# Self-attention of a perceiver layer: weights handed over transposed and split by GpSimd, scores and value products as four tiles of the array, output projection in f32r

## The edit

The host hands over the four attention weights transposed and the q and k biases as columns. GpSimd makes high and low parts of each weight, half a weight at a time (a copy and a subtraction of 128x1024): q and k at the end of the cross-attention, between its splits of the values; v and o at the start of the self-attention. Their place is that of the context's high and low parts. The weight transposes, qz and its memset, and GpSimd's copies of K and V slices go. A head's score product uses 32 rows of the array and its value product 32 columns. Probability and transposed tiles have two buffers, DVE copies one transposed bank of three, and the value products are turned out as high and low parts (one 128x256 copy on ACT, one subtraction on DVE). The output projection is three f32r products; that of the first batch is issued within the last step. The loops over steps are unrolled.

```diff
+def weight_part(pool, prob, w_hi, w_lo, w, half, hi_ok, lo_ok, count):
+    k = KC // RT
+    raw = prob[:, half, w * k * D:(w + 1) * k * D].rearrange("p (c n) -> p c n", c=k)
+    at = slice(half * k, (half + 1) * k)
+    pool.tensor_copy(w_hi[:, w, at, :], raw).then_inc(hi_ok, 1)
+    pool.wait_ge(hi_ok, count)
+    pool.tensor_tensor(w_lo[:, w, at, :], raw, w_hi[:, w, at, :].bitcast(F32), ALU.subtract).then_inc(lo_ok, 1)
...
 # cross, GpSimd, last group
             for n in range(SB - 1):
                 values_low(u, n + 1)
-                if n == 3:
+                if n == 2:
                     output_low(u)
+                if n >= 3:
+                    w, half = (n - 3) // 2, (n - 3) % 2
+                    pool.wait_ge(s["mask_ld"], (B * 2 + (w + 1) * RT) * 16)
+                    pool.wait_ge(s["ring_full"], LAST - 2 * QT)
+                    weight_part(pool, prob, w_hi, w_lo, w, half, s["aw_hi"], s["aw_lo"], n - 2)
...
 # selfattn, GpSimd
-            nc.gpsimd.memset(qz[:, :, :, :], 0.0).then_inc(c, 1)
...
+            pool.wait_ge(s["xn_ready"], 1)
+            for i in range(2 * 2):
+                w, half = 2 + i // 2, i % 2
+                if i == 2:
+                    pool.wait_ge(s["wo_ld"], RT * 16)
+                weight_part(pool, prob, w_hi, w_lo, w, half, s["w_hi"], s["w_lo"], i + 1)
...
 # selfattn, DVE
+            for n in range(N):
+                if n < N - 1:
+                    scores(n + 1, 0)
+                inverse(n, 1)
+                if n < N - 1:
+                    scores(n + 1, 1)
+                    inverse(n + 1, 0)
+                turned(n)
+                if n:
+                    output_low(n - 1)
...
 # selfattn, TensorE
-            for i in range(2 * KC):
-                weight(i)
...
-                    pe.matmul(s_ps[it][k][:, :], ks[it][:, :], qz[:, bass.ds(n, 1), hs, 0:(it + 1) * P].rearrange("p o h j -> p (o h) j"),
+                for h in range(HC):
+                    rows = slice(h * HW, (h + 1) * HW)
+                    pe.matmul(s_ps(h, it), kT[rows, c, tokens(n, it)], qT[rows, c, b * TQ:b * TQ + (it + 1) * P],
                               start=True, stop=True).then_inc(s["s_ps"], 1)
...
-                    m = pe.matmul(o_ps[it][:, :], vs[it][:, j, :], cT[it][:, j, :], start=j == 0, stop=j == it)
-                m.then_inc(s["o_ps"], 1)
+                    for h in range(HC):
+                        rows = slice(h * HW, (h + 1) * HW)
+                        m = pe.matmul(o_ps[rows, it, :], V[:, n, j, rows], cT[n % 2][it][:, j, h * P:(h + 1) * P], start=j == 0, stop=j == it)
+                        if j == it:
+                            m.then_inc(s["o_ps"], 1)
...
+            def out(i):
+                pe.wait_ge(s["o_lo"], (i // RT + 1) * KC)
+                pe.wait_ge(s["w_lo"], 4)
+                pe.wait_ge(s["s_ok"], unit(N - 1, 1))
+                for n, (o, w, c) in enumerate((o, w, c) for o, w in ((ol, w_hi), (oh, w_lo), (oh, w_hi)) for c in range(KC)):
+                    m = pe.matmul(s_all[:, i, :], o[:, i // RT * KC + c, i % RT, :], w[:, 3, c, :], start=n == 0, stop=n == 3 * KC - 1)
+                m.then_inc(s["out_ps"], 1)
+            for n in range(N):
                 for it in range(RT):
-                    transposes(n, it, first)
-                    if not last:
-                        scores(n + 1, it, False)
-                    if it == 1:
-                        values(n, 0, first)
-                    elif not first:
-                        values(n - 1, 1, second)
+                    if n == N - 1:
+                        out(it)
+                    elif it == 0:
+                        scores(n + 1, 0)
+                        scores(n + 1, 1)
+                    transposes(n, it)
+                    if n and it == 0:
+                        values(n - 1, 0)
+                        values(n - 1, 1)
+            values(N - 1, 0)
+            values(N - 1, 1)
+            for i in range(RT, TT):
+                out(i)
```

More of the change, by code:

```diff
@@ L239, in _, with cross @@
                     m.then_inc(q_ps, 1)
-def cross(nc, ctx_in, mask, wk, wv, wo, q_dram, v_dram, attn_w, X, ident, prob, more):
+def cross(nc, ctx_in, mask, wk, wv, wo, q_dram, v_dram, attn_w, X, ident, prob, more, w_hi, w_lo):
     RING = 4
@@ L1063, in selfattn @@
         xh, xl = t.sb("xh", [P, KC, B * TQ], F32R), t.sb("xl", [P, KC, B * TQ], F32R)
[L1064 to L1067, removed]
+        bias_cols = t.sb("bias_cols", [P, 2, KC])
         vo_bias = t.sb("vo_bias", [P, 2, D])
-        qz = t.sb("qz", [P, N, HC, TQ])
-        kT = t.sb("kT", [P, N, TQ])
+        qT, kT = t.sb("qT", [P, KC, B * TQ]), t.sb("kT", [P, KC, B * TQ])
@@ L1080, in selfattn @@
[L1080 to L1087, removed]
+        sc = [[t.sb(f"sc{q}{i}", [P, HC, (i + 1) * P]) for i in range(RT)] for q in range(2)]
@@ new lines, in selfattn, with s_ps @@
+        mx, nmax, rsum = ([[t.sb(f"{n}{q}{i}", [P, HC]) for i in range(RT)] for q in range(2)] for n in ("mx", "nmax", "rsum"))
+        cT = [[t.sb(f"cT{q}{i}", [P, i + 1, HC * P]) for i in range(RT)] for q in range(2)]
+        oh, ol = t.sb("oh", [P, N, RT, P], F32R), t.sb("ol", [P, N, RT, P], F32R)
+        s_all = t.ps("s", [P, HC, BANK])
+        bank = [t.ps(f"bank{i}") for i in range(4)]
+        t_ps = (bank[0:1], bank[1:3])
+        def s_ps(h, it):
+            return s_all[:, h, it * P:it * P + (it + 1) * P]
@@ L1090, in selfattn, with unit, tokens @@
         block = ctx.enter_context(nc.Block())
-        def parts(n, it):
-            heads = HC // (it + 1)
-            return [(slice(j * heads, (j + 1) * heads), n * BANKS + (it + j + 1)) for j in range(it + 1)]
+        def unit(n, it):
+            return n * RT + it + 1
+        def tokens(n, it):
+            return slice(n // KC * TQ + it * P, n // KC * TQ + (it + 1) * P)
         @block.sync
@@ new lines, in _ @@
+            pool.wait_ge(s["vo_ld"], 32)
+            for i in range(TT):
+                nc.gpsimd.tensor_tensor(X[:, i, :], X[:, i, :], vo_bias[:, 1, :], ALU.add).then_inc(s["xb_ok"], 1)
+            def normalise(n, it):
+                heads = HC // (it + 1)
+                pool.wait_ge(s["inv_ok"], unit(n, it))
+                w = sc[n % 2][it][:, 0:heads, :]
+                nc.gpsimd.tensor_tensor(w, w, rsum[n % 2][it][:, 0:heads].unsqueeze(2).to_broadcast([P, heads, (it + 1) * P]), ALU.mult).then_inc(s["norm_ok"], 1)
@@ L1183, in _ @@
+            v.wait_ge(s["b_ld"], 32)
             for c in range(KC):
                 v.wait_ge(s["q_ps"], c + 1)
-                for h in range(HC):
[L1186 to L1201, removed]
-                    m.then_inc(s["s_ok"], 1)
-                    v.wait_ge(s["s_ok"], done)
-                    v.tensor_scalar(nmax[it][:, hs], mx[it][:, hs], -1.0, None, ALU.mult).then_inc(s["max_ok"], 1)
+                v.tensor_scalar(qT[:, c, :], s_all[:, c, :], bias_cols[:, 0, c:c + 1], HW ** -0.5, ALU.add, ALU.mult).then_inc(s["q_ok"], 1)
@@ L1215, in outputs @@
-            def outputs(n, it):
-                v.wait_ge(s["o_ps"], n * RT + (it + 1))
-                for h in range(HC):
-                    w = slice(h * HW, (h + 1) * HW)
-                    m = v.tensor_copy(oT[w, bass.ds(n, 1), it * P:(it + 1) * P].rearrange("p o j -> p (o j)"), o_ps[it][w, h * P:(h + 1) * P])
-                m.then_inc(s["o_ok"], 1)
-            def steps(n, first, last):
-                for it in range(RT):
-                    if it == 0:
-                        inverse(n, 1)
-                    elif not last:
-                        inverse(n + 1, 0)
-                    if not last:
-                        scores(n + 1, it)
-                    if it == 1:
-                        outputs(n, 0)
-                    elif not first:
-                        outputs(n - 1, 1)
+                    v.wait_ge(s["inv_ok"], unit(n, it))
@@ L1240, in _ @@
                 v.wait_ge(s["v_ps"], i + 1)
-                v.tensor_tensor(V.rearrange("p (b c) r n -> p b r c n", b=B)[:, i // RT, i % RT], bank[4 + i][:, :].rearrange("p (c n) -> p c n", c=KC),
+                v.tensor_tensor(V.rearrange("p (b c) r n -> p b r c n", b=B)[:, i // RT, i % RT], bank[i][:, :].rearrange("p (c n) -> p c n", c=KC),
                                 vo_bias[:, 0, :].rearrange("p (c n) -> p c n", c=KC), ALU.add).then_inc(s["v_ok"], 1)
-            steps(0, True, False)
-            with v.Fori(1, N - 1) as n:
-                steps(n, False, False)
-            steps(N - 1, False, True)
-            outputs(N - 1, 1)
-            v.wait_ge(s["xb_ok"], 1)
-            for i in range(TT):
-                v.wait_ge(s["out_ps"], i + 1)
-                v.tensor_tensor(X[:, i, :], X[:, i, :], bank[i][:, :], ALU.add).then_inc(s["out_ok"], 1)
+            for n in range(N):
[8 more added lines that the diff above has]
+                    output_low(n - 1)
+            for i in range(RT):
+                residual(i)
```

(161 more changed lines are left out.)

119 lines of the change are left out of this document (40 added, 79 removed).

## The computation

```python
# self-attention: 16 heads of 32, B = 2, T = 256, D = 512
def proj_split(w, bias):
    y = x @ w.T + bias
    return y.reshape(B, T, H, HD).transpose(0, 2, 1, 3).reshape(B * H, T, HD)
Q = proj_split(q_w, q_b); K = proj_split(k_w, k_b); V = proj_split(v_w, v_b)
S = jnp.einsum('hid,hjd->hij', K, Q) * SCALE
S = jnp.where(delta < 0, -jnp.inf, S) + decay
C = jax.nn.softmax(S, axis=-1)
attn = jnp.einsum('hij,hjd->hid', C, V)
return attn.reshape(...).transpose(0, 2, 1, 3).reshape(B, T, D) @ o_w.T + o_b
```

## Where the time went without the edit

| what | value |
|---|---|
| time, median of 3 | 2028.45 us |
| profiled execution, its own time | 2026.92 us |
| its span | 2025.2 us |
| PE busy | 1945.5 us (96%) |
| DVE / ACT / POOL busy | 1131.0 / 983.2 / 316.4 us |
| self-attention starts in the trace | 1428.27 us |
| experts start in the trace | 1564.66 us |

### One profiled run, no edit

One profiled execution on the slowest core, in us unless ns is written; L12 is line 12 of the kernel. 1 busy time (PEld: TensorE's weight loads), 2 busy tenths in 40 slices (PEclk: granted clock), 3 DMA queues, 4 the chain that ended last, 5 costly groups with the idle time before them and its releaser, 6 DMA issues. The chain is left out here.

```text
span 2025.2 us, 32167 instructions
## 1 busy us (share of the span) xinstructions
PE 1945.5 (96%) x10292; PEld 1611.8 (80%) x10292; DVE 1131.0 (56%) x2516; ACT 983.2 (49%) x2076; POOL 316.4 (16%) x252
## 2 busy tenths in 40 slices
PE   7899999999999999999999999999788999999998
PEld 5787888888888778878888888887553688999997
DVE  3457677677677665767677677766766530000002
ACT  3303776676577571066677577667254441121111
POOL 0300111211211113011211211122233200000001
PEclk9999999999999999999999999999899899999998
DMA  6652111111111155411111111113100907666442
GB/s 208 205 190 71 37 45 45 48 33 49 44 31 41 40 184 188 135 35 40 50 36 44 44 32 48 36 31 115 32 0 21 341 0 258 223 257 247 181 182 65
DMA packets 122798, 198.08 MB, mean 98 GB/s; under 512 B 12205, under 2 KB 61541, under 8 KB 118624
## 3 DMA queue, kind: packets, MB, share of 16 engines
q1 hardware_dynamic: 118768, 188.59, 28.0%
q10 hardware_dynamic: 2672, 4.55, 0.7%
q0 software_dynamic: 1280, 3.93, 0.6%
HBM read 151.50 MB, written 45.81 MB: 97 GB/s over the span
## 5 line engine op out<-in xcount | busy, mean ns | idle before, releaser
L747 DVE TENSOR_TENSOR crs_ptl<-crs_tp,crs_pth 128x512 fp32r<-128x512 f32 x512 | 352.6, 689 | 178.2 <-ACT crs_pth L587 177.8
L587 ACT ACTIVATE crs_pth<-crs_tp 128x512 fp32r<-128x512 f32 x504 | 301.6, 599 | 244.6 <-PE crs_tp L960 241.4
L511 POOL TENSOR_TENSOR crs_vl<-crs_vraw,crs_vh 128x512 fp32r<-128x512 f32 x128 | 165.1, 1290 | 1081.0 <-ACT crs_vh L594 1081.0
L951 PE MATMUL crs_ring<-crs_kh,crs_ql 128*128 128x512 f32 x512 | 233.9, 457 | 0.0
L970 PE MATMUL crs_ov<-crs_ptl,crs_vh 128*128 128x512 f32 x512 | 209.6, 409 | 9.7 <-DVE crs_ptl L747 8.8
L970 PE MATMUL crs_ov<-crs_pth,crs_vh 128*128 128x512 f32 x512 | 202.2, 395 | 0.0
L951 PE MATMUL crs_ring<-crs_kh,crs_qh 128*128 128x512 f32 x512 | 201.5, 394 | 0.0
L951 PE MATMUL crs_ring<-crs_kl,crs_qh 128*128 128x512 f32 x512 | 200.9, 392 | 0.0
L970 PE MATMUL crs_ov<-crs_pth,crs_vl 128*128 128x512 f32 x512 | 200.1, 391 | 0.0
L576 ACT ACTIVATE crs_prob<-crs_prob,crs_nmax 128x512 f32<-128x512 f32 (+1 forms) x192 | 166.2, 867 | 65.4 <-DVE crs_nmax L762 65.4
L960 PE MATMUL crs_tp<-all_ident,crs_prob 128*128 128x128 f32 x1024 | 195.1, 272 | 3.0 <-ACT crs_more L576 3.0
(11 more groups left out here) (268 smaller groups left out, 3407.9 us busy)
## 6 DMA issues: line engine op xcount, KB each, us to landing
moe_w<-in_L_ffn_w SPq DMA_DIRECT2D x48, 1024.0 KB, 13.0
v_scratch<-crs_more SPq DMA_DIRECT2D x64, 512.0 KB, 2.9
crs_vraw<-v_scratch SPq DMA_DIRECT2D x128, 256.0 KB, 2.7
ex_w<-in_L_ffn_w SPq DMA_DIRECT2D x16, 1024.0 KB, 13.7
crs_prob<-in_ctx SPq DMA_DIRECT2D x16, 512.0 KB, 4.7
crs_wo<-in_L_xattn_Wo SPq DMA_DIRECT2D x16, 512.0 KB, 4.2
moe_w<-in_L_ffn_sw SPq DMA_DIRECT2D x8, 1024.0 KB, 13.6
qry_wq<-in_L_xattn_Wq SPq DMA_DIRECT2D x16, 256.0 KB, 3.8
```

The costliest lines, as they stand in the source:

```text
L511: nc.gpsimd.tensor_tensor(vl[:, n % VR, :, :], vraw[:, :, :], vh[:, n % VR, :, :].bitcast(F32), ALU.subtract).then_inc(s["v_lo"], 1)
L587: act.activation(pth[:, k % PT, :], tp[k % PT][:, :], ACT.Copy).then_inc(s["pt_hi"], 1)
L747: v.tensor_tensor(ptl[:, k % PT, :], tp[k % PT][:, :], pth[:, k % PT, :].bitcast(F32), ALU.subtract).then_inc(s["pt_lo"], 1)
L951: m = pe.matmul(ring[at % RING][:, :], a[:, t // RT, rows], w[:, n % KR, :], start=i == 0, stop=i == 2)
```

## On the chip

Faster: a run takes 1.6% less time than it did.

The changed kernel takes 1997.12 us (median of 4 runs, 1993.36 to 1997.82) against 2028.95 us before; the ratio is 0.9839, with a 95% interval of 0.9822 to 0.9856. It is faster by 31.8 us.

The account below looks back on a forecast made before the run. The self-attention was taken as a serial stage, its savings coming off the end one for one. Terms of 8 + 6.5 + 14 + 6 - 2 = 32.5 us gave about 1996.5 us, range 1984 to 2010.

Parts of the forecast that it names:

- That the tiles overlap: Self-attention steps: the four tiles were taken to overlap on TensorE, which 5.6 us a step needs.
- The rival named for that case: Self-attention steps: tiles only run one after another by their columns; a step stays near 7 us, time about 2008 us.
- The steps: Eight self-attention steps, last V tile to output projection: from 7.3 us each to 5.6, so 14 us go.
- The reading that DVE was the busiest engine before: Self-attention steps: DVE is busiest; its 2.3 us of 32x128 copies per step become one subtraction, about 0.4 us.
- The opening: Start of self-attention to Q's products, 20.5 us: without weight transposes and the 6.93 us memset, 8 us go.
- Turning and splitting x: Opening of the self-attention, estimated at 6 us, beside 6.3 us for layernorm.
- the stretch from Q's products to the first scores: Self-attention, between Q and K's products and the first scores: another 32 transposes run there, 6.5 us go.
- The output: Output projection: 13.90 us of f32 become 10.9 of f32r, half within the last step; some 6 us go.
- The cost in the cross-attention: Last group of the cross-attention: GpSimd's added copies and subtractions hold the value products back, 2 us lost.
- The sum foretold: Whole kernel: opening 8, transposes 6.5, steps 14, output 6, less 2 in the cross-attention, 32.5 us.

## Looking back

### Why the prediction was right, and the term that was mis-sized

Forecast was 1996.5 us, in a range of 1984 to 2010; measured 1997.12.

**The main cause.** The largest part of the gain lies in the eight steps of the self-attention: a steady step went from 7.44 to 5.00 us. Three parts of the change are each needed for it, as undoing them one at a time shows. With the score and value products on the whole array, not on four tiles of it, a step takes 6.65 us and the kernel 2010.88; TensorE is then busy all 26.60 us of four steps, where in the changed kernel it is busy 3.55 of 5.00. With the eight small DVE copies of 32x128 put back a step takes 8.24 us and the kernel 2019.04. With one score buffer for two it takes 9.2 us and the kernel 2022.38. These losses (13.8, 21.9 and 25.3 us) can't be added: each one alone is more than the steps' whole gain (10.6 us from the last V tile to the last piece of output projection), because the step is a ring from DVE to GpSimd to TensorE and back, with no slack, and in the first case because TensorE has no idle time left. That GpSimd no longer copies slices of K and V, and that the loops are unrolled, was not undone alone; what these two give is not known.

**That the tiles overlap** was taken for granted, and holds: 16 score instructions take 0.94 us on 32 rows each and 2.79 us on all 128, at the same number of columns and full clock, a factor of 3.0. The Trainium skill, "TensorE: Matmul & The Clock Gate", in its part on packing small matmuls, gives 3.07 for four row tiles of 512 columns; the trace agrees, with f32 operands and 128 and 256 columns. The rival named for that case, the tiles one after another by their columns, was put at 7 us a step and 2008 us; measured 6.65 and 2010.88.

**The steps** were put at 5.6 us and 14 us of gain, from about 5 us of work each on DVE and ACT. In a steady step DVE has 4.47 us and ACT 4.94, and the step is 5.00. The reading that DVE was the busiest engine before was not right: in a steady step it was busy 6.53 us and TensorE 6.68. The steady step came out better, the gain smaller: 12.0 us with the first scores. The first two steps took 5.88 and 5.72 us at a granted clock of 0.71, and the last step, which holds half of the output projection and nothing to overlap its softmax with, runs from 1516.41 to 1527.58, 11 us. A steady period times the number of steps overstates what a loop of eight gives.

**The opening** was put at 8 us, and gave 9.0. Layernorm was estimated at 6.3 us without the memset and took 6.3, for 10.6 before. A memset of the old length put back on GpSimd, in four pieces, delays Q's first product by 3.3 us: DVE's operations beside it take longer (the last four, on 128x512, 3.85 us for 1.91). Turning and splitting x, up to Q's first product, was put at 6 us and took 5.2. The clock took a part of that back: x's 16 transposes took 3.67 us at a granted clock of 0.50, for 1.94 at 1.00 before, and Q's first product came 5.1 us after their start, for 3.8.

**The term that was mis-sized** is the stretch from Q's products to the first scores: 6.5 us were to go with 32 transposes, 3.0 went. The transposes did go, and with the wait behind them they had taken 6.4 us (1470.65 to 1477.04). Three things took 3.4 us back. First, Q's first tile, 12 products, took 4.7 us (1441.55 to 1446.23) for 2.85 before, as the granted clock was 0.58 there for 1.00. Before the change TensorE had turned weights and x from 1439.67 on, with pauses of 1.1 and 1.9 us; after it TensorE turned x alone, after 7.6 us of idling. With 24 idle transposes put in front, while layernorm runs, that tile took 2.8 us. So the same removal that saved TensorE's work most likely cost 1.8 us of clock; it is not certain, as in one of six profiles without these transposes the tile also ran at full clock (2.9 us). The Trainium skill, "TensorE: Matmul & The Clock Gate", in its part on the clock gate, has the array's clock at 1.2 GHz by default and at 2.4 after activity; the granted clock of 0.50 after the idling and 1.00 once the products had run agrees. Second, 1.0 us is a wait that nobody had counted: the transposes had stood between K's products and the first scores, and now TensorE is idle 0.87 us there until ACT has copied out the last tile of K. Third, 0.6 us: all Q and K products follow each other at 0.233 us for 0.227 before. No run tells why.

**The output** was put at 6 us and gave 6.5, although its first products after the last value products again ran slow (four in 1.87 us, at 1527.58).

**The cost in the cross-attention** was put at 2 us, too high: GpSimd's copy took 1.05 us and not the 1.5 that was guessed, so a block's GpSimd work of 4.9 us all but fits. In the profiled execution the last value split is 1.1 us late by it; over seven executions with this cross-attention the cost is between nothing and 1.5 us, 0.8 in the mean.

The sum foretold was 32.5, and 2028.45 less that is 1995.95, not quite the 1996.5 written down; the profiles give 29.1 and the medians 31.8. Too much was claimed for the transposes (3.5 us) and the steps (2), too little for the opening (1) and the output (0.5). That the forecast came within 0.6 us is therefore in part luck, as the kernel's own runs spread over 4.5 us; that it fell well inside the range is not.

### What to carry to other kernels

Where small stages hand on in a ring from engine to engine, price both the busiest engine and the ring, and take the longer. In the changed kernel they come out alike: ACT is busy 4.94 us of a step of 5.00, and the ring through DVE, GpSimd and TensorE is 5.00. In the variants they part. With 2.38 us of copies back on DVE the step is 8.24 us while DVE, the busiest engine, has 6.7 us of work; with one score buffer it is 9.2 us while ACT has still about 4.95. With the products on the whole array TensorE's own 6.65 us are the step. Take the first and the last turns of the loop separately. When work goes from an engine, ask what it had hidden: here 32 transposes had covered the wait for K's last tile. When a change takes work off TensorE just ahead of dense products, look in the profile at the granted clock of those products before the saving is booked. Idle transposes in a wait that is there anyway went with 2.0 us less up to the end of Q's first tile; the medians differ by 4.5 us, which is not clear of the spread of the runs.

### What the runs showed of the hardware that was not expected

The clock multiplies a small delay. With one score buffer, and with the small copies put back, a longer wait of TensorE in each step (1.7 to 1.8 us at a time) came with a granted clock of 0.55 and 0.62 instead of 1.00, and the slower transposes then lengthened the step again: by 0.88 us of 8.24 with the small copies, by 1.35 of 9.21 with one score buffer. With one score buffer, sixteen transposes of the identity a step, in those waits, brought the clock to 0.99 and the step to 7.86.

GpSimd's normalising of 128x512 takes 1.54 us when DVE multiplies its own half at the same time, and 1.04 when it does not (1508.96 and, for the first tile, 1511.35 in the changed kernel), so up to 0.5 us of each 5.00 us step lies in that meeting. The two calls also differ in layout, two heads of 256 columns and four of 128, and no run parts the two causes. The Trainium skill, "SBUF — State Buffer", section on who interferes with whom, has a DVE instruction with two SBUF inputs contend with a GpSimd one that reads SBUF; the trace fits, as both of these read two tensors there.
